# Adding the kept similarities on VectorE, routing uncentred x1, and reordering GpSimd, ScalarE and PE

## What was changed

PE no longer adds `sig2` through the identity: it sums x and the transposes, and VectorE adds `sig2` in SBUF (`stats2`), so x1 stands in `sig2`. Moments and routing read x1 there, and routing takes it uncentred with a gate difference whose mean has been removed (`centre_gate`). Batches are mixed and counted at other steps (`mixed_at`, `placed_at`), the warm-up matmuls are fewer groups, the gate weights are loaded at the start, `split_down` goes from GpSimd to VectorE ahead of the last segment, and the orders on ScalarE and GpSimd are different.

```diff
-    WARM = (13, 6, 5, 3, 10)
+    WARM = (13, 10, 10)
+        def mixed_at(b):
+            return G * SEGMENTS[b][0] + (1 if b else 0) if b < B - 1 else None
+        def placed_at(b):
+            return mixed_at(b) + 1 if b < B - 1 else None
...
         # PE, mix_x(t)
-                    pe.wait_ge(row_ready, R * t)
+                    pe.wait_ge(x1_added, R * t)
...
         # PE, mix_kept(t)
-                for r in range(R):
-                    pe.matmul(mix_ps[:, r, :], ident[:, :], sig2[:, r, :], start=False, stop=False, skip_group_check=True)
...
         # PE, segment(b)
+                    if n == placed_at(b):
+                        count_before(b + 1)
                     if n == end and drawn_early(b + 1):
                         transpose_x(units[-1] + 1)
...
-                    if b < B - 1:
-                        if n == first:
-                            mix_kept(b + 1)
-                        if n == first + 1:
-                            count_before(b + 1)
+                    if n == mixed_at(b):
+                        mix_kept(b + 1)
...
         # PE, before the segments
+            pe.wait_ge(const_ready, 1)
+            mix_x(0)
             project(2)
             keep_warm(WARM[1])
+            mix_kept(0)
             similarities(2)
-            pe.wait_ge(const_ready, 1)
+            project(3)
+            count_before(0)
             keep_warm(WARM[2])
-            mix_x(0)
-            mix_kept(0)
-            keep_warm(WARM[3])
-            project(3)
-            keep_warm(WARM[4])
             similarities(3)
-            count_before(0)
...
         # ACT, sigmoid2(t), and centre(t)
-                    act.wait_ge(mixed_ready, t)
+                    act.wait_ge(row_ready, R * t)
+                    act.wait_ge(sel_ready, t)
-                    ins = nc.scalar.activation(rows[:, i, XC:XC + D], mix_ps[:, i % R, :], ACT.Identity,
+                    ins = nc.scalar.activation(rows[:, i, XC:XC + D], sig2[:, i % R, :], ACT.Identity,
                                                bias=minus_mean[:, i:i + 1])
+            def centre_gate():
+                act.wait_ge(gate_apart, 1)
+                nc.scalar.activation(gate_sb[:, 1, :], gate_sb[:, 0, :], ACT.Identity, scale=-0.5 / D,
+                                     accum_out=gate_mean[:, :]).then_inc(gate_meant, 1)
+                act.wait_ge(gate_meant, 1)
+                nc.scalar.activation(gate_diff[:, :], gate_sb[:, 0, :], ACT.Identity, scale=0.5,
+                                     bias=gate_mean[:, 0:1]).then_inc(gate_ready, 1)
...
         # ACT, segment(b)
-                    if b < B - 1 and n == first + 1:
-                        centre(b + 1)
                     if n < end:
                         silu_of(n)
-                        if not late(n // G):
-                            u_of(n)
+                    if n == placed_at(b):
+                        centre(b + 1)
+                    if n < end and not late(n // G):
+                        u_of(n)
...
         # ACT, before the segments
+            split_gate_up(4)
+            moments_of_x(1)
             copy_sim(2)
-            act.wait_ge(gate_in, 16)
-            nc.scalar.mul(gate_sb[:, :, :], gate_sb[:, :, :], 0.5).then_inc(gate_halved, 1)
-            split_gate_up(4)
-            split_gate_up(5)
-            moments_of_x(1)
-            split_gate_up(6)
             centre(0)
             copy_projections(3)
             sigmoid2(1)
             copy_sim(3)
+            split_gate_up(5)
+            split_gate_up(6)
             split_gate_up(7)
...
         # DVE, stats2(t) and route(t)
-                    n = step(nc.vector.bn_stats(stat2[:, i, :], mix_ps[:, i % R, :]))
+                    nc.vector.tensor_tensor(sig2[:, i % R, :], sig2[:, i % R, :], mix_ps[:, i % R, :],
+                                            ALU.add).then_inc(x1_added, 1)
+                for i in range(R * t, R * (t + 1)):
+                    dve.wait_ge(x1_added, i + 1)
+                    n = step(nc.vector.bn_stats(stat2[:, i, :], sig2[:, i % R, :]))
...
-                    dve.wait_ge(row_ready, i + 1)
-                        out=gate_prod[:, :], in0=rows[:, i, XC:XC + D], scalar=1.0, in1=gate_diff[:, :],
+                        out=gate_prod[:, :], in0=sig2[:, i % R, :], scalar=1.0, in1=gate_diff[:, :],
...
         # DVE, the order
-            ahead = (2, 3, 2, 0)
+            ahead = (1, 2, 2, 0)
...
                 stats2(t)
-                if not last:
-                    rank(t + 1, ahead[t])
...
+            for i in range(PIECES):
+                split_down(i)
             x_lo(units[0])
...
         # POOL, before the segments
             scale_of_x(0)
+            pool.wait_ge(gate_in, 16)
+            nc.gpsimd.tensor_tensor(gate_sb[:, 0, :], gate_sb[:, 0, :], gate_sb[:, 1, :], ALU.subtract).then_inc(gate_apart, 1)
...
             split_gate_up(3)
+            rstd_of_x1(0)
+            sort_rows(0)
+            scale_of_x(1)
             split_gate_up(4)
-            rstd_of_x1(0)
-            scale_of_x(1)
-            sort_rows(0)
             split_gate_up(5)
+            scale_of_x(2)
+            pool.wait_ge(kept_ready, 2)
             split_gate_up(6)
-            split_gate_up(7)
-            pool.wait_ge(kept_ready, 2)
-            scale_of_x(2)
-            for i in range(3):
-                split_down(i)
...
         # POOL, in the segments
-                    if b < B - 1 and n == first + 1:
+                    if n == placed_at(b):
                         rstd_of_x1(b + 1)
-                        if b == 0:
-                            scale_of_x(3)
-                            split_down(3)
                     if n < end and not late(n // G):
                         h_of(n)
-                    if b < B - 1 and n == first + 1:
+                    if n == placed_at(b):
                         sort_rows(b + 1)
+                        if b == 0:
+                            split_gate_up(7)
+                            scale_of_x(3)
...
-                        if b == 0:
-                            split_down(4)
-                            split_down(5)
-                        if b == 1:
-                            split_down(6 + (n - 2 - first) // G)
```

More of the change, by code:

```diff
@@ L83, in xattn_ffn_kernel @@
         gate_diff = sb("gate_diff", [P, D])
+        gate_mean = sb("gate_mean", [P, 1])
         gate_prod = sb("gate_prod", [P, D], BF16)
@@ L156, in xattn_ffn_kernel @@
         gamma_ready, q_copied, k_copied, sim_copied = sem("gamma_ready"), sem("q_copied"), sem("k_copied"), sem("sim_copied")
-        sig_raw, sig_ready, ln_mixed, gate_halved = sem("sig_raw"), sem("sig_ready"), sem("ln_mixed"), sem("gate_halved")
+        sig_raw, sig_ready, ln_mixed, gate_meant = sem("sig_raw"), sem("sig_ready"), sem("ln_mixed"), sem("gate_meant")
         gu_hi_ready, d_hi_ready, xt_hi_ready, silu_ready, u_ready = sem("gu_hi_ready"), sem("d_hi_ready"), sem("xt_hi_ready"), sem("silu_ready"), sem("u_ready")
@@ L165, in xattn_ffn_kernel @@
         mean1_ready, spread1_ready = sem("mean1_ready"), sem("spread1_ready")
-        kept_ready, mixed_added, stats2_ready = sem("kept_ready"), sem("mixed_added"), sem("stats2_ready")
+        kept_ready, x1_added, stats2_ready = sem("kept_ready"), sem("x1_added"), sem("stats2_ready")
+        gate_ready = sem("gate_ready")
         sel_ready, row_ready, dest_ready, count_ready = sem("sel_ready"), sem("row_ready"), sem("dest_ready"), sem("count_ready")
@@ L171, in xattn_ffn_kernel @@
         pool_step, mean1_back, ln1_ready, ve2_ready, rstd2_ready = sem("pool_step"), sem("mean1_back"), sem("ln1_ready"), sem("ve2_ready"), sem("rstd2_ready")
-        tokens_ready, gate_diff_ready, pad_ready = sem("tokens_ready"), sem("gate_diff_ready"), sem("pad_ready")
+        tokens_ready, gate_apart, pad_ready = sem("tokens_ready"), sem("gate_apart"), sem("pad_ready")
         def first_of_segment(u):
@@ L307, in count_before @@
                 pe.wait_ge(sel_ready, t + 1)
-                pe.wait_ge(row_ready, R * (t + 1))
+                pe.wait_ge(x1_added, R * (t + 1))
                 two = sel[:, R * t:R * (t + 1)]
@@ L449, in _ @@
             act.dma_start(gamma_in[:, :], gamma_raw.partition_broadcast(P)).then_inc(gamma_landed, 16)
+            act.dma_start(gate_sb[:, :, :], gate_w.partition_broadcast(P)).then_inc(gate_in, 16)
             act.preload_act_table(ACT.Silu)
@@ L557, in u_of @@
                 if n == 0:
-                    act.wait_ge(gate_diff_ready, 1)
+                    act.wait_ge(gate_ready, 1)
                 if n >= 2:
@@ L630, in segment @@
                         split_down(7)
-                    if b < B - 2 and n == first + 2:
+                    if b < B - 2 and n == placed_at(b) + 1:
                         mix_ln1(b + 2)
-                    if b < B - 2 and n == first + 2:
                         sigmoid2(b + 2)
@@ L641, in _ @@
             mix_ln1(0)
```

(29 more changed lines are left out.)

## The computation

```python
sim = einsum('bhnd,bhmd->bnm', Q, K) / (sqrt(d) * H)      # Q, K from ctx (64 features)
threshold = top_k(sim, 76)[0][:, :, -1:]
A = sigmoid(sim) * (sim >= threshold)
A = (A + swapaxes(A, -1, -2)) * 0.5
x = x + (1 - gamma) * layernorm(x) + gamma * A            # called x1 below

z = layernorm(x)
probs = softmax(z @ gate_w.T)                             # two experts
sel, top_w = argmax(probs), the probability of it
h = silu(z @ w_gate[sel].T) * (z @ w_up[sel].T)           # 1024 hidden features
x = x + top_w * (h @ w_down[sel].T)
```

## The kernel as it stood

| what | value |
|---|---|
| median of 3 runs | 160.93 us (160.57 to 161.86) |
| the profiled execution's own time | 160.89 us |
| its span in the profile | 159.1 us |
| busy, PE / DVE / ACT / POOL | 130.5 / 88.3 / 81.5 / 79.2 us |
| granted TensorE clock, mean of the span | 0.891 |
| PE busy in 30 to 40 us, at clock | 1.50 of 10 us, 0.79 |
| PE busy in 55 to 60 us, at clock | 2.73 of 5 us, 0.62 |
| PE busy in 80 to 140 us, at clock | 58.78 of 60 us, 1.00 |
| first transposes of h of step 1 start (`ht_ps`) | 57.27 us |
| wait of `ht_ps` for POOL's h before that | 3.38 us |
| POOL h product (L900), mean of one | 1.271 us |
| transposes of h (`ht_ps`) in a step of the busy stretch | 0.44 us |

### One profiled run, no edit

One profiled execution on the slowest core, in us unless ns is written; L12 is line 12 of the kernel. 1 busy time (PEld: TensorE's weight loads), 2 busy tenths in 40 slices (PEclk: granted clock), 3 DMA queues, 4 the chain that ended last, 5 costly groups with the idle time before them and its releaser, 6 DMA issues.

```text
span 159.1 us, 2469 instructions
## 1 busy us (share of the span) xinstructions
PE 130.5 (82%) x629; PEld 100.4 (63%) x629; DVE 88.3 (55%) x324; ACT 81.5 (51%) x178; POOL 79.2 (50%) x109
## 2 busy tenths in 40 slices
PE   7640999900899469798899999999999999999980
PEld 4410458500646257686787788787877888888870
DVE  0499993999995899619998005100114423253420
ACT  3186459995653724537495524825425544352410
POOL 6059839879899880594534675653440002011022
PEclk9955557995579955999999999999999999999999
DMA  3899992012000003010030010031121001001000
GB/s 75 272 340 394 397 402 106 2 36 70 2 0 0 2 33 100 0 37 0 33 89 12 33 37 0 4 115 52 37 59 43 0 0 37 0 0 36 0 2 33
DMA packets 6157, 11.50 MB, mean 72 GB/s; under 512 B 959, under 2 KB 3391, under 8 KB 6144
## 3 DMA queue, kind: packets, MB, share of 16 engines
q1 hardware_dynamic: 4960, 8.94, 16.7%
q0 software_dynamic: 816, 2.12, 3.8%
q10 hardware_dynamic: 368, 0.30, 0.6%
HBM read 9.10 MB, written 2.38 MB: 72 GB/s over the span
## 4 chain that ended last, share of the span: by engine, by line
PE 63%; DVE 13%; POOL 10%; issue 4%; DMA 4%; ACT 2%; SPq 1%; POOLq 1%; DVEq 0%; ACTq 0%
PE gu_ps L351 27%; PE y_ps L375 12%; PE y_ps L382 7%; PE ht_ps L361 5%; DVE left L709 4%; DMA d_raw<-w_down_dram 4%; DVE top L699 4%; PE gu_ps L279 3%; POOL d_lo L857 2%; PE mix_ps L291 2%; PE mix_ps L301 2%; PE mix_ps L298 2%; PE y_ps L253 2%; POOL gu_lo L851 2%; POOL h L900 2%
## 5 line engine op out<-in xcount | busy, mean ns | idle before, releaser
L913 POOL DMA_INDIRECT out_dram<-o,ux x9 | 8.9, 992 | 38.3 <-DVE o L797 34.3
L699 DVE MAX8 top<-left 128x8 f32<-128x256 f32 x72 | 26.5, 406 | 0.0
L709 DVE MATCH_REPLACE8 left<-top,left 128x256 f32<-128x256 f32 x64 | 25.5, 402 | 0.0
L851 POOL TENSOR_TENSOR gu_lo<-gu_raw,gu_hi 128x512 fp32r<-128x512 f32 x16 | 19.9, 1268 | 10.0 <-ACT gu_hi L514 6.9
L549 ACT ACTIVATE silu<-gu_ps,ux 128x512 f32<-128x512 f32 x18 | 12.4, 688 | 20.2 <-PE gu_ps L351 19.3
L351 PE MATMUL gu_ps<-gu_hi,xt_hi 128*128 x64 | 21.3, 413 | 0.6 <-issue 0.4
L375 PE MATMUL y_ps<-d_raw,ht_f 128*128 x80 | 21.1, 417 | 0.0
L351 PE MATMUL gu_ps<-gu_hi,xt_lo 128*128 x64 | 19.9, 393 | 0.0
L351 PE MATMUL gu_ps<-gu_lo,xt_hi 128*128 x64 | 19.9, 393 | 0.0
L780 DVE SCALAR_TENSOR_TENSOR h<-gu_ps,w2r,silu 128x512 f32<-128x512 f32 x8 | 6.0, 751 | 23.1 <-PE gu_ps L351 23.1
L900 POOL TENSOR_TENSOR h<-h,silu 128x512 f32<-128x512 f32 x10 | 12.7, 1271 | 11.2 <-ACT h L561 11.2
(11 more groups left out here) (120 smaller groups left out, 252.3 us busy)
## 6 DMA issues: line engine op xcount, KB each, us to landing
gu_raw<-w_gate_up_dram SPq DMA_DIRECT2D x8, 512.0 KB, 10.4
d_raw<-w_down_dram SPq DMA_DIRECT2D x8, 256.0 KB, 11.1
ux<-sorted_rows SPq DMA_DIRECT2D x9, 130.0 KB, 2.1
rows<-x_dram SPq DMA_DIRECT2D x1, 768.0 KB, 8.7
rows<-x_dram SPq DMA_DIRECT2D x1, 256.0 KB, 4.3
h<-gate_w_dram ACTq DMA_DIRECT2D x1, 256.0 KB, 6.3
ctx_sb<-ctx_t_dram SPq DMA_DIRECT2D x1, 192.0 KB, 6.4
out_dram<-o,ux POOLq DMA_INDIRECT x9, 2.4
```

What stands on the lines that cost most here:

```text
L699: ins = nc.vector.max(top8[:, n % 2, r, :], of)
L709: removed[r] = step(nc.vector.match_replace(left[:, r, :], top8[:, n % 2, r, :], of, LOWEST))
L851: ins = nc.gpsimd.tensor_tensor(gu_lo[:, at:at + half], gu_raw[:, at:at + half], gu_hi[:, at:at + half].bitcast(F32), ALU.subtract)
L913: nc.gpsimd.indirect_dma_start(out=out[:, :], out_offset=bass.IndirectOffsetOnAxis(ap=ux[:, u % NUX, ID:ID + 1].bitcast(U32), axis=0), in_ ...
```

## Expected

Up to about 64 us a relay across VectorE, PE, GpSimd and a unit's load was taken to bound the kernel; then PE hardly stops. 160.9 - 3.0 - 3.9 - 0.3 - 1.7 + 4.0 = 156.0 us, range 152.5 to 160.0.

## Measured

Change in run time: -1.1%.

The changed kernel takes 158.67 us (median of 4 runs, 158.53 to 161.2), the kernel before 160.75 us (4 runs, 160.31 to 161.86). The ratio is 0.989 with a 95% interval of 0.9849 to 0.9932, so it is about 1.1% faster, a gain of 2.1 us where 4.9 were forecast (160.9 to 156.0). The chip has a slower state in some executions, as in the one of 161.2 us, and all ratios and intervals here leave such runs out, while the medians hold all runs. The profiled executions took 160.89 us before, with a span of 159.1 us, and 158.53 us after, with a span of 156.8 us.

The account below looks back on a forecast made before the run.

Parts of the forecast that it names:

- 3.0 us at the head: Before unit 0: first scatter leaves some 4 to 5 us sooner, of which only part counts; gain 3.0 us.
- The limit of 3.0 us taken from ScalarE's idle time: ScalarE had just 3.03 us idle before copying unit 0 and keeps almost the same work, which caps the head's gain.
- Not every microsecond ahead of PE's busy stretch reaches the end: Behind the relay, up to about 64 us, PE hardly stops, so each microsecond won ahead should reach the end.
- The `d_lo` term, 3.9 us: GpSimd loses `d_lo` ahead of both products h of unit 0, 2.65 and 1.23 us on the chain; gain 3.9 us.
- The scaling moved behind the scatter, 0.3 us: The scaling of the last batch moves behind the scatter; counted as a gain of 0.3 us.
- The identity matmuls, 1.7 us: VectorE's additions replace 0.86 us of PE a batch; 1.7 us gained for two batches mixed inside PE's busy stretch.
- The late mixing, minus 4.0 us: Batches 2 and 3 mixed one step later: unit arrives after 9.8 us, PE has 7.8 us work; 2.0 us lost per border.

## Afterwards

### Why the direction was right and the size was not

The prediction was 156.0 us with a range of 152.5 to 160.0; the kernel took 158.67 us after 160.75, so the gain was 2.1 us and not 4.9. The main cause of the measured gain is that GpSimd no longer computes the low parts of the down weights (`d_lo`) ahead of the products h of unit 0. With that part alone the kernel before fell from 160.69 to 158.27 us, and with that part alone undone the changed kernel took 160.95 us, no faster than before (160.32 us on the same chip). The rest of the change gains and loses in about equal measure. Of that rest, the early gate and the late mixing were undone one by one; the fewer warm-up matmuls, the new order on ScalarE, VectorE's additions and the routing of uncentred rows were not.

- **The step that failed: 3.0 us at the head.** The prediction said that the first scatter would leave 4 to 5 us sooner, because the mixing of batch 0 no longer stands behind similarities and warm-up and "the gate is prepared early", and that ScalarE would let 3.0 us of it through. The first scatter left at 32.98 us after 33.09, and the first product of unit 0 started at 42.35 us after 42.42: 0.07 us were won. The preparation was counted as free. Its 256 KB load took part of the DMA engines' time while the first weights were coming in, and its centring stood on ScalarE (0.41 and 0.51 us) ahead of the copies that PE waited for. The similarities of batch 1 began at 18.56 instead of 15.91 us. With the gate loaded and centred late and all else as changed, the kernel took 156.09 us, the first scatter left at 29.75 us and the first product of unit 0 started at 39.12 us, 3.3 us earlier than before the change. So the omitted cost was 2.6 us of the kernel's time (158.67 - 156.09): about 1.5 for the load and 1.1 for the centring, told apart by a run with the centring alone late, 157.57 us. The limit of 3.0 us taken from ScalarE's idle time was sound: in the kernel with the late gate the transposes of unit 0 came 4.30 us sooner than before the change, but the first product only 3.30.
- **Not every microsecond ahead of PE's busy stretch reaches the end**, as the prediction had assumed. With the gate late, PE started on unit 1 at 58.67 us instead of the changed kernel's 62.78, 4.11 us sooner, and the kernel gained 2.6. The 24 matmuls that follow on the first products of unit 1 took 6.82 us instead of 5.61, with a granted clock of 0.82 instead of 1.00 between 60 and 65 us.
- **The `d_lo` term, 3.9 us, was somewhat too large.** The prediction counted in full what GpSimd no longer does ahead of the two products h of unit 0, 2.65 and 1.23 us on the chain of waits. Taken away, they uncovered the next wait close behind: in the changed kernel GpSimd idles 0.95 and 1.34 us ahead of the two products, for ScalarE's copy of PE's result. PE gained 2.65 us from the first product of unit 0 to the second transposes of h and 0.72 us from there to the first product of unit 1, 3.4 in all, and the kernel before with `d_lo` alone moved gained the same (2.62 and 0.78). End to end this part is worth 2.3 to 2.4 us by the medians of the two runs that move it alone, the first of them with an interval of 1.8 to 4.4 us. Work taken from a chain gives at most its duration, less if another input arrives soon after.
- **The scaling moved behind the scatter, 0.3 us.** No run shows this term. What PE gained behind the second transposes of h, 0.72 us, comes with `d_lo` alone as well, without the moved scaling.
- **The clock was not counted, and gave little.** The down step of unit 0 fell from 6.03 to 3.62 us, with granted clocks of 0.62 and 0.70 before and 1.00 after. PE then waited 2.26 us for the rows of unit 1, whose transposes start 6.4 us behind the end of GpSimd's second product. With `d_lo` alone moved the down step took 4.87 us and that wait 0.53, and from the second transposes of h to the first product of unit 1 it was 8.17 us there and 8.23 in the changed kernel.
- **The identity matmuls, 1.7 us, were about right.** The prediction took 0.86 us for each of the two batches that are mixed while PE is busy. With everything as changed but the mixing one step earlier, the second and third segments are 1.07 and 0.84 us shorter than before the change, from the first product to the last transposes of h; 0.26 of it is a shorter wait for the routing of batch 2 (0.54 instead of 0.80 us), so 1.65 us are left. For batch 0 VectorE's additions take 0.75 us on the chain in place of the 0.86 us of matmuls.
- **The late mixing, minus 4.0 us, was foreseen but sized too large.** The prediction's mechanism was that the scatter waits for the product h of the middle step, so that its load comes too late at both borders. It does: the scatter follows on that product, and PE waits 0.57 and 0.99 us for the load, not 2.0 at each. From the second scatter to the transposes it was 4.9 us at the first border (77.52 to 82.43) and not 5.6; the work of PE in that time was added up as 7.8 us, where its terms give 7.7, and the 1.5 us for transposes in it stood in no row. From the last transposes of h to the next segment's first product the changed kernel takes 2.26 and 0.88 us more than the kernel before. At the first of the two borders the largest part, 1.02 us with a wait of 0.65 us for `xt_hi`, is put down to ScalarE, whose scaling and sigmoid for the next batch moved on as well and stood ahead of `ht_f` and `xt_hi`. With the mixing one step earlier and all else as changed, the kernel took 155.40 us, 3.3 us less; in the traces the stretch from the first product of unit 1 to the first product of unit 5 is 2.82 us shorter: 3.31 us less at the two borders and 0.49 us more inside the segments, where the late mixing had saved something.

Put together: 3.0 + 3.9 + 0.3 + 1.7 - 4.0 = 4.9 us were forecast. By the traces it was 0.07 at the head, 3.37 within unit 0, 2.08 from the first product of unit 1 to that of unit 5 as it is with the mixing left early, and -2.82 for the late mixing, less 0.4 us in the last segment that no run was made for: 2.3 us of span. The head is 2.9 us of the difference, and the other terms together were 0.3 us better than forecast. Without the early gate and the late mixing the change would have been worth much more: that kernel took 152.94 us, 5% under the one before (ratio 0.952, 0.9423 to 0.9618).

### What to carry to other kernels

Preparation moved to the very start is not free because its engine idles there. Ask what the transfer shares the DMA engines with and which program order it lengthens; here a load of 256 KB and 0.9 us of ScalarE cost 2.6 us, more than the 2.1 us that the whole change gained. When a stage is moved one step later to relieve a chain, follow everything that moves with it to the next border: the load that has to return by then, and the other engines' work that now stands in front of it. And when work is taken off a chain, look for the next input of the same instruction before counting its full duration.

### What the runs showed of the hardware that was not expected

- The same subtraction for `d_lo`, 128x512 f32 elements, took 1.28 us on GpSimd (eight in 10.2 us, in the kernel before) and 0.86 us on VectorE (eight in 6.90 us, in the changed kernel). The Trainium skill (GPSIMD Engine Reference, Elementwise — side-by-side cycle accounting) states 1.96 times as long on GpSimd for an addition of 2,048 elements to a partition; the ratio here, at 512 and for a subtraction, is 1.5, and for this kernel the measured ratio counts.
- The record of the granted clock did not always agree with the matmuls. In the stretch from 10 to 20 us the changed kernel's record shows 0.50, that of the kernel with the gate centred late 1.00. The four matmuls of the similarities of batch 1, in that stretch or across its end, took 2.04 us in both, where the same four for batch 3 took 1.13 us at 32.72 us in the changed kernel. Three runs of the changed kernel within 0.21 us of each other (158.53, 158.59 and 158.74 us) have mean granted clocks of 0.898, 0.965 and 0.898 on record. The duration of a known group is the safer reading, and the clocks named above are to be read with the durations beside them.

The windows of those two kernels (window, length, then busy time and instructions of PE, PEld, DVE, ACT and POOL, granted clock, DMA share, GB/s), the changed one first:

```profile
10.00:20.00 10.00, 3.40 (x8) 1.90 (x8) 10.00 (x42) 7.65 (x15) 7.77 (x11) 0.50 1.04 379
```

```profile
10.00:20.00 10.00, 4.03 (x9) 1.99 (x9) 10.00 (x43) 6.91 (x12) 7.73 (x10) 1.00 1.04 375
```
